# A third buffer for one value tile, three probability buffers, an earlier transpose group, and inverse norms by a GpSimd power

### Which function is being tuned?

```
x = layernorm(tokens); h = rmsnorm(x) * norm_w
q, k, v = h @ Wq, h @ Wkv            # q and k: each head divided by its norm, times (gamma + 1) * 8
s = tanh(q k^T / 50) * 50 / 8        # causal
o = sum over the two query heads of softmax(s) v;  a = o @ Wout
x1 = tokens + layernorm(a)
y = real(ifft(fft(layernorm(x1)) w)) + bias   # one 128x128 matrix, made once
out = x1 + layernorm(y)
```

### What was edited?

The `vs32` buffers become one per tile: three for tile 2, two for tile 3, and the copy into one waits for the value products that read the same buffer before. Probabilities use three buffers in place of four. The transposes and copies of pair 3 stand ahead of the value products (and the exp) in iteration step i = 2. The inverse norms, 14 VectorE steps for two token tiles before, are two maxima and one power on GpSimd, with their own semaphores.

```diff
-        vs32 = [sb(f"vs32_{i}", [P, T - HALF_J, KH, DH + 1]) for i in range(2)]
-        prob = [sb(f"prob{i}", [P, P_LEN]) for i in range(4)]
+        vs32 = {t: [sb(f"vs32_{t}_{i}", [P, KH, DH + 1]) for i in range(3 if t == HALF_J else 2)]
+                for t in range(HALF_J, T)}
+        prob = [sb(f"prob{i}", [P, P_LEN]) for i in range(3)]
...
             # TensorE and ScalarE, step i of a batch
+                    if i == 2:
+                        transposes(b, 3, par)          # ScalarE: t_copy(b, 3)
                     if i >= 1:
                         values(b, par, G * i - 2)      # ScalarE: exp(b, G * i - 1)
...
-                    if i == 2:
-                        transposes(b, 3, par)          # ScalarE: t_copy(b, 3)
...
             # ScalarE, p_copy
-                    wait(act, av_done, UN * (m - 1))
-                    dst = vs32[par][:, t - HALF_J, :, 0:DH]
+                    bufs = vs32[t]
+                    wait(act, av_done, UN * (m + 1 - len(bufs)))
+                    dst = bufs[m % len(bufs)][:, :, 0:DH]
...
             # ScalarE, tanh
-                    wait(act, av_done, q - 3)
+                    wait(act, av_done, q - 2)
...
             # GpSimd
+            def inverse_norms(m, half, par):
+                for n in range(2):
+                    t = 2 * half + n
+                    wait(gp, ssq_done, T * m + t + 1)
+                    gp.tensor_scalar(ssg[:, n], ssq[:, t], floor[par][:, t:t + 1], None, ALU.max).then_inc(ssg_done, 1)
+                wait(gp, ssg_done, T * m + 2 * half + 2)
+                wait(gp, norm_done, T * (m - 1) + 2 * half + 2)
+                gp.tensor_tensor(rn[:, 2 * half:2 * half + 2], ssg[:], minus_half[:], ALU.pow).then_inc(rn_done, 1)
...
+                    if prep and i == 0:
+                        inverse_norms(nb, 0, 1 - par)
                     mask(b, G * i)
...
                     if prep and i == 1:
+                        inverse_norms(nb, 1, 1 - par)
                         v_halves(nb, 1 - par)
...
             # VectorE
-            def inverse_norms(m, half, par):           # 14 steps, each waiting for the one before
...
-                for k in range(3):
-                    then(ve.tensor_tensor(ysq[:], r, r, ALU.mult))
-                    then(ve.tensor_tensor(yxx[:], ysq[:], ssh[:], ALU.mult))
-                    then(ve.scalar_tensor_tensor(out=r, in0=yxx[:], scalar=1.5, in1=r, op0=ALU.add, op1=ALU.mult))
...
             # VectorE, normalize
-                wait(ve, sq_done, T * m + t + 1)
+                wait(ve, rn_done, 2 * m + t // 2 + 1)
```

More of the change, by code:

```diff
@@ L16 @@
 FP16 = mybir.dt.float16
-INT32 = mybir.dt.int32
 ALU = mybir.AluOpType
@@ L41 @@
 HALF_J = 2
-RN_STEPS = 14
 def bank_sequence(b):
@@ L106, in build @@
         gain = sb("gain", [P, UN])
-        minus_half = sb("minus_half", [P, T])
+        minus_half = sb("minus_half", [P, 2, HEADS])
         xin = [sb(f"xin{i}", [P, T, D]) for i in range(2)]
@@ L115, in build @@
         ssq = sb("ssq", [P, T, HEADS])
-        ssg = sb("ssg", [P, 2 * HEADS]); ssh = sb("ssh", [P, 2 * HEADS])
-        ysq = sb("ysq", [P, 2 * HEADS]); yxx = sb("yxx", [P, 2 * HEADS])
-        bits = sb("bits", [P, 2 * HEADS], INT32)
+        ssg = sb("ssg", [P, 2, HEADS])
         rn = sb("rn", [P, T, HEADS])
@@ L176, in build @@
         v16_done = sem("v16_done")
-        sq_done = sem("sq_done"); ssq_done = sem("ssq_done"); rn_chain = sem("rn_chain"); norm_done = sem("norm_done")
+        sq_done = sem("sq_done"); ssq_done = sem("ssq_done"); ssg_done = sem("ssg_done"); rn_done = sem("rn_done"); norm_done = sem("norm_done")
         s_done = sem("s_done"); tanh_done = sem("tanh_done"); exp_done = sem("exp_done")
@@ L352, in values @@
                             else:
-                                mm = pe.matmul(o, prob[k % 4][:, at:at + P], vs32[par][:, j - HALF_J, head, :],
+                                vs = vs32[j][b % len(vs32[j])]
+                                mm = pe.matmul(o, prob[q % 3][:, at:at + P], vs[:, head, :],
                                                start=False, stop=(j == t))
@@ L578, in tanh @@
                 at = P_AT[u][0]
-                act.activation(prob[k % 4][:, at:at + 2 * w].rearrange("p (g n) -> p g n", g=2),
+                act.activation(prob[q % 3][:, at:at + 2 * w].rearrange("p (g n) -> p g n", g=2),
                                score[(UNITS * k + u) % 2][:, :, 0:w], ACT.Tanh).then_inc(tanh_done, 1)
@@ L584, in exp @@
                 wait(act, tanh_done, UNITS * (q + 1))
-                act.activation(prob[k % 4][:], prob[k % 4][:], ACT.Exp, bias=exp_bias[:, 0:1],
+                act.activation(prob[q % 3][:], prob[q % 3][:], ACT.Exp, bias=exp_bias[:, 0:1],
                                scale=SOFTCLAMP * DH ** -0.5).then_inc(exp_done, 1)
@@ L593, in iteration @@
                     tanh(b, G * i, 1)
+                    if i == 2:
+                        t_copy(b, 3)
                     if i >= 1:
@@ L605, in iteration @@
                         o_copy(b)
-                    if i == 2:
-                        t_copy(b, 3)
                     if ahead and i >= 2:
@@ L671, in _ @@
                 gp.memset(vs16[i][:, :, :, DH:DH + 1], 1.0).then_inc(s_gp, 1)
-                gp.memset(vs32[i][:, :, :, DH:DH + 1], 1.0).then_inc(s_gp, 1)
-            gp.wait_ge(s_gp, 5)
+            for bufs in vs32.values():
+                for v in bufs:
+                    gp.memset(v[:, :, DH:DH + 1], 1.0).then_inc(s_gp, 1)
+            gp.wait_ge(s_gp, 8)
             gp.sem_inc(s_const, 1)
@@ L681, in rstd @@
                 wait(gp, ve_done[k], batch + 1)
-                gp.tensor_tensor(rs[:], ve[:], minus_half[:], ALU.pow).then_inc(rs_done[k], 1)
+                gp.tensor_tensor(rs[:], ve[:], minus_half[:, 0, 0:T], ALU.pow).then_inc(rs_done[k], 1)
             def rstd_tokens(m, par):
@@ L708, in mask @@
                 wait(gp, exp_done, q + 1)
-                pr = prob[k % 4]
+                pr = prob[q % 3]
                 blocks = (pr[:, 0:1024].rearrange("p (g n) -> p g n", g=2)[:, :, 0:P],
@@ L737, in _ @@
             rstd_tokens(0, 0)
+            for half in range(2):
+                inverse_norms(0, half, 0)
             rstd_tokens(1, 1)
@@ L837, in sum_squares @@
                   .then_inc(ssq_done, 1)
-            def inverse_norms(m, half, par):
[L842 to L859, removed]
-                for k in range(3):
-                    then(ve.tensor_tensor(ysq[:], r, r, ALU.mult))
-                    then(ve.tensor_tensor(yxx[:], ysq[:], ssh[:], ALU.mult))
-                    then(ve.scalar_tensor_tensor(out=r, in0=yxx[:], scalar=1.5, in1=r, op0=ALU.add, op1=ALU.mult))
             def normalize(m, t, par):
                 q = qk[par][:, t, :].rearrange("p (h d) -> p h d", d=DH)
-                wait(ve, sq_done, T * m + t + 1)
+                wait(ve, rn_done, 2 * m + t // 2 + 1)
                 ve.tensor_tensor(q, q, rn[:, t].rearrange("p (h o) -> p h o", o=1).broadcast_to([P, HEADS, DH]),
@@ L876, in halves @@
                 wait(ve, av_done, q - 1)
-                ve.tensor_copy(p_hi[k % 2][:], prob[k % 4][:, 0:P_HALF]).then_inc(hi_done, 1)
+                ve.tensor_copy(p_hi[k % 2][:], prob[q % 3][:, 0:P_HALF]).then_inc(hi_done, 1)
                 wait(ve, hi_done, q + 1)
-                ve.tensor_tensor(p_lo[k % 2][:], prob[k % 4][:, 0:P_HALF], p_hi[k % 2][:], ALU.subtract)\
+                ve.tensor_tensor(p_lo[k % 2][:], prob[q % 3][:, 0:P_HALF], p_hi[k % 2][:], ALU.subtract)\
                   .then_inc(lo_done, 1)
@@ L966, in iteration @@
                         second_residual(p - 1)
-                    if prep and i == 1:
-                        inverse_norms(nb, 1, 1 - par)
                     if not post and i == 2:
@@ L975, in iteration @@
                         sum_squares(b + 2, i - 2)
-                    if ahead and i == 3:
-                        inverse_norms(b + 2, 0, par)
             token_stats(0, 0)
@@ L985, in _ @@
                     sum_squares(0, t)
-                inverse_norms(0, half, 0)
                 for t in (2 * half, 2 * half + 1):
@@ L991, in _ @@
                 sum_squares(1, t)
-            inverse_norms(1, 0, 1)
             batches(iteration)
```

### What did one profiled run look like?

One profiled execution on the slowest core, in us unless ns is written; L12 is line 12 of the kernel. 1 busy time (PEld: TensorE's weight loads), 2 busy tenths in 40 slices (PEclk: granted clock), 3 DMA queues, 4 the chain that ended last, 5 costly groups with the idle time before them and its releaser, 6 DMA issues.

```text
span 778.1 us, 15539 instructions
## 1 busy us (share of the span) xinstructions
PE 657.3 (84%) x6556; PEld 463.5 (60%) x6556; DVE 523.6 (67%) x956; ACT 519.9 (67%) x581; POOL 228.4 (29%) x318
## 2 busy tenths in 40 slices
PE   4757998979897998979897998979898898898862
PEld 2224666647664666747565676647575577776752
DVE  3554776757766777858766787757676787765633
ACT  1637886687776868677866867857876776778410
POOL 1021441034403434144312343144321244313201
PEclk9969998989898999989989899989999898999756
DMA  4000010000000100010000100000000000010010
GB/s 125 0 14 1 1 29 1 2 1 15 1 1 1 29 14 2 2 28 14 2 1 1 29 1 1 2 12 18 1 2 1 28 2 2 2 28 2 2 28 14
DMA packets 14432, 8.94 MB, mean 11 GB/s; under 512 B 657, under 2 KB 14106, under 8 KB 14362
## 3 DMA queue, kind: packets, MB, share of 16 engines
q1 hardware_dynamic: 14362, 7.94, 3.6%
HBM read 5.84 MB, written 2.10 MB: 10 GB/s over the span
## 4 chain that ended last, share of the span: by engine, by line
PE 59%; ACT 23%; DVE 10%; issue 4%; POOL 2%; DMA 1%; SPq 0%; POOLq 0%; ACTq 0%; DVEq 0%
PE bank L295 15%; PE score L322 14%; PE acc L353 9%; ACT prob L586 8%; ACT prob L579 6%; PE acc L347 6%; PE acc L349 5%; PE bank L373 4%; ACT sq L566 4%; PE bank L306 4%; DVE p_lo L879 3%; DVE p_hi L877 2%; ACT kT L535 2%; PE bank L362 1%; POOL prob L714 1%
## 5 line engine op out<-in xcount | busy, mean ns | idle before, releaser
L714 POOL TENSOR_SCALAR_AFFINE_SELECT prob<-prob 128x256 f32<-128x256 f32 (+1 forms) x192 | 90.0, 498 | 458.0 <-ACT prob L586 458.0
L579 ACT ACTIVATE prob<-score 128x768 f32<-128x768 f32 (+1 forms) x192 | 161.3, 880 | 71.6 <-PE score L322 69.3
L322 PE MATMUL score<-qT,kT 64*128 64x512 f32 (+3 forms) x1024 | 171.2, 464 | 3.1 <-issue 2.3
L877 DVE CAST p_hi<-prob 128x1792 f16<-128x1792 f32 x64 | 78.1, 1220 | 120.4 <-POOL prob L714 120.4
L347 PE MATMUL acc<-vs,p_hi 128*128 128x65 f16 x896 | 135.3, 198 | 24.6 <-DVE og L890 19.0
L586 ACT ACTIVATE prob<-prob,exp_bias 128x2560 f32<-128x2560 f32 x64 | 155.3, 2426 | 0.0
L295 PE MATMUL bank<-w_c,xT 128*128 128x512 f32 x256 | 135.6, 678 | 14.4 <-ACT vf L525 7.0
L353 PE MATMUL acc<-vs,prob 128*128 128x65 f32 x768 | 143.9, 299 | 0.0
L349 PE MATMUL acc<-vs,p_hi 128*128 128x64 f16 x896 | 134.6, 198 | 0.0
L349 PE MATMUL acc<-vs,p_lo 128*128 128x64 f16 x896 | 134.2, 198 | 0.0
L347 PE MATMUL acc<-vs,p_lo 128*128 128x65 f16 x896 | 133.9, 197 | 0.0
(11 more groups left out here) (111 smaller groups left out, 785.1 us busy)
## 6 DMA issues: line engine op xcount, KB each, us to landing
xin<-in_L_attn_tokens_dram SPq DMA_DIRECT2D x8, 256.0 KB, 2.9
xres<-in_L_attn_tokens_dram SPq DMA_DIRECT2D x8, 256.0 KB, 3.1
out_dram<-res SPq DMA_DIRECT2D x8, 256.0 KB, 2.4
prob<-in_L_attn_Wkv_dram SPq DMA_DIRECT2D x1, 512.0 KB, 4.8
prob<-in_L_attn_Wq_dram SPq DMA_DIRECT2D x1, 512.0 KB, 5.7
w_out<-in_L_attn_Wout_dram SPq DMA_DIRECT2D x1, 256.0 KB
late<-dft_dram SPq DMA_DIRECT2D x1, 192.0 KB
late<-n_L_ffn_w_freq_real_dram SPq DMA_DIRECT2D x1, 64.0 KB
```

The costliest lines, as they stand in the source:

```text
L322: mm = pe.matmul(s[:, h, at:at + N - j * P], kT[i % 2][rows, j * P:(j + 1) * P], qT[i % 2][rows, g, j * P:N], start=True, stop=True)
L579: act.activation(prob[k % 4][:, at:at + 2 * w].rearrange("p (g n) -> p g n", g=2), score[(UNITS * k + u) % 2][:, :, 0:w], ACT.Tanh).then_i ...
L714: gp.affine_select(out=blk, in_=blk, compare_op=ALU.is_ge, fill=0.0, base=0, pattern=[[0, 2], [0, 2], [1, P]] if n == 1 else [[0, 2], [1, P]],
L877: ve.tensor_copy(p_hi[k % 2][:], prob[k % 4][:, 0:P_HALF]).then_inc(hi_done, 1)
```

### How long did it take before?

| | |
|---|---|
| measured, median of 3 | 778.54 us (774.54 to 778.65) |
| the profiled execution, its time / span | 779.82 us / 778.1 us |
| granted TensorE clock, mean | 0.918 |
| TensorE (PE) busy | 657.3 us, 84% |
| VectorE (DVE) busy | 523.6 us, 67% |
| ScalarE (ACT) busy | 519.9 us, 67% |
| GpSimd (POOL) busy | 228.4 us, 29% |
| chain that ended last | PE 59%, ACT 23%, DVE 10%, issue 4%, POOL 2% |

### Did it help?

Faster: a run takes 2.9% less time than it did.

The changed kernel takes 755.38 us (median of 4, 754.89 to 756.29) against 778.60 us (median of 4) for the kernel before: a ratio of 0.9712, 95% interval 0.9675 to 0.9749. So it is faster by 23 us, inside the range of 736 to 760 us, and 10 us behind the predicted 745 us.

The account below looks back on a forecast made before the run. TensorE was taken to bound the kernel, busy 84% of the span. From 778.60 us, a gain of 6 x (5.0 + 1.1) = 37 us, less some 4 us for another wait and the start, gave 745 us, range 736 to 760.

Parts of the forecast that it names:

- The gain of the third buffer: At a batch's start, ScalarE's copy of value tile 2 no longer waits: 6 x (5.0 + 1.1) = 37 us gained.
- some 4 us for a wait that turns up elsewhere and for the start: Taken off the 37 us gain, for a wait appearing in another place and for the kernel's start.
- The power's own size: GpSimd's power on 48 columns: between little more than the 1.0 us of four columns and 12 us.
- 5 us of it would be hidden behind the first exp of a batch: Between the exp's end and the scores ahead of its value products, 9.25 us before, about 5 us of power is hidden.
- the slow case: Power costs 12 us twice per batch ahead of masks, value products held over 6 us: 785 us; chance of slower 0.07.
- Three probability buffers cost nothing: The product that a tanh must wait for stands ahead of its scores on TensorE anyway: no cost.
- The transposes' place is neutral: Moving the transpose group exchanges one short wait for the key copy with another: seems neutral.
- taking the steps off VectorE gains little: VectorE's norm chain, its two first steps 16.6 us in all, is mostly hidden, so removing it gives little.

### Why was the prediction right, and 10 us too low?

**The gain of the third buffer was right in cause and size.** It was put at six iterations of 5.0 us of wait plus 1.1 us of lower clock, 37 us. The kernel before with the third buffer and three probability buffers alone took 739.5 us against 776.8 us, 37.3 us less. The changed kernel with two buffers again took 789.4 us, and ScalarE's six waits for the old value products were back, 30.2 us in all. The split came out a little otherwise than forecast. In the traces of these two kernels TensorE's waits for the key copies fell from 41.2 to 16.4 us, so by 4.1 us an iteration rather than 5.0. Its projections took 8.1 us less and its head transposes 4.1 us less, together 2.0 us an iteration rather than 1.1. That the two differences cancel in the sum is luck. So the main cause of the measured gain is this: the copy of the value tile no longer stops ScalarE's list for 5 us in six batches, with the exp, squares, tanh and key copy behind it.

**The term that was mis-sized is the deduction: "some 4 us for a wait that turns up elsewhere and for the start".** The sum had no other place for the power's price. It came to 14 to 16 us: the whole change gained 23.2 us where the buffers alone gained 37.3, and 755.4 - 739.5 is 15.9. Nearly all of it is the power: with the transposes put back, the kernel differs from the one with the buffers alone only in where the inverse norms are made, and it took 757.7 us.

- In the set-up: batch 0's two powers of 8.05 us each stand between the sums of squares and the normalization, with nothing beside them to do. VectorE waited 8.60 us for each, where its own 14 steps took about 3.4. The first tanh came at 74.6 us instead of 64.8. With batch 0's norms alone put back on VectorE it came at 64.1 us and the kernel took 746.2 us, 9.2 us less. The prediction's 4 us named the start, but it priced the power only inside a batch.
- In the batches: a further 7 us (746.2 - 739.5, the moved transposes included). Two of the four middle batches took 86 us rather than 82; in them TensorE ran its value products, scores and projection at a granted clock of 0.50 behind waits of 2.8 and 2.7 us. In the two short ones the clock stayed at 1.00 behind waits of 2.8 us. With the buffers alone the wait is 2.0 us. The price is measured; that the power brings the lower clock about is argued, and what decides between a long and a short batch stays open.

**The power's own size, "between little more than 1.0 and 12 us", held**: 8.05 us. That 5 us of it would be hidden behind the first exp of a batch also held: that exp ended at 412.07 us in one batch, its mask began at 416.63, and TensorE did not wait for it. The second power of the batch, which stands ahead of the value halves and another mask, had not been looked at apart from the slow case. That case, 12 us twice and value products held up by over 6 us, did not come; they were held up by 3.1 and 3.4 us, in two batches only.

**Three probability buffers cost nothing, as forecast.** The kernel with them and the third value buffer reached the full 37 us, and all idle time that ScalarE had ahead of its tanh there (63.7 us) ended with scores, none with value products. **The transposes' place is neutral, as forecast**: put back, the kernel took 757.7 us (751.0 to 759.8) against 755.4, and 678.4 us from the first tanh to the end against 678.8. **That taking the steps off VectorE gains little was not tried by itself**, since no run makes the inverse norms without VectorE's steps or the power. What the runs show agrees: with the buffers alone, none of VectorE's 14 steps stands in the chain that ended last in any batch. VectorE's busy time fell by 53 us with the whole change, and with the value buffer at two again the batches took as long as before (712.6 against 713.3 us). As moved to GpSimd, the steps cost time.

### What carries over to other kernels?

Where an engine works through its list in order, a copy that waits for a late buffer stops all that stands behind it: add up the idle time just ahead of that copy over the iterations, and add what the lower clock behind the gap costs. Before work goes from a busy engine to an idle one, ask whether the busy engine's steps were on the path at all, and price the new operation in every place where it stands, the set-up too, where nothing hides it. A change of several parts can gain as a whole while one part loses: the buffers alone would have given 37 us rather than 23.

### What did the hardware show that was not expected?

The power's time on GpSimd grows with the columns: 1.01 us at the least for 4 and 8.05 us for 48, so by (8.05 - 1.01) / 44 = 0.16 us a column on 128 partitions, between these two sizes. The Trainium skill's "GPSIMD Engine Reference", section "4.1 Engine selection", sends an elementwise addition, multiplication or maximum to VectorE and calls GpSimd about two times slower on two inputs. It says nothing of a power; this case's trace agrees with the choice for it too, with a larger factor, 2.9: VectorE's 12 steps behind the two maxima ran from 30.69 to 33.51 us before the change, 2.8 us for what the power does in 8.05.

Two engines held each other up in one order and not in the other. VectorE's rows, then GpSimd's, of the kernel after:

```profile
378.38 2.02 DVE L870 TENSOR_TENSOR p_lo<-prob,p_hi 128x1792 f16<-128x1792 f32 x1
...
439.60 0.69 DVE L888 TENSOR_TENSOR otok<-og 128x512 f32<-128x512 f32 x1
```

```profile
378.48 2.80 POOL L683 TENSOR_TENSOR ln<-ln,minus_half 128x4 f32<-128x4 f32 x1
...
439.00 8.05 POOL L705 TENSOR_TENSOR rn<-ssg,minus_half 128x48 f32<-128x48 f32 x1
```

The 4-column power that began 0.10 us into VectorE's subtraction took 2.80 us, 1.8 more than its 1.01. But VectorE's addition of two operands at 439.60 us, in the middle of the 48-column power of 439.00 to 447.05, took its usual 0.69 us. The Trainium skill's "SBUF — State Buffer", section "SBUF: two separate sides", says that VectorE, for an operation with two inputs in SBUF, and GpSimd, for one that reads SBUF, need a shared pair of ports, which goes to whichever starts first for the whole instruction while the other fully blocks. Subtraction, addition and both powers are such operations. The subtraction and the 4-column power agree with it; the addition does not, since it did not wait for the 48-column power.

TensorE's clock answered two like gaps differently: behind a wait of 2.8 us it stayed at 1.00 in one batch (2.4 GHz), behind one of 2.7 us it fell to 0.50 (1.2 GHz) in the next, and the two batches took 81.5 and 85.9 us.
